# Token work of the next row over five bodies, context low halves in two pieces, and GpSimd's rounding difference in step 3

## The edit

The ten pieces of `norm_tokens` ran in steps 5 to 14 of body 1; they now run in steps 4, 6, 10 and 12 of bodies 1, 2 and 3. The magnitudes and GpSimd's rounding of the two token tiles were both in body 5 (steps 7 and 10, and 8 to 12); they are now in step 6 and steps 7 and 9 of bodies 4 and 5, one tile each. VectorE's low half of each part of the context was one instruction; it is now two, in different steps. ScalarE's high half of the second part moves from step 4 to step 2 of body 6, and the second token transpose `XA1` from step 3 to step 4. GpSimd's difference that ends the rounding of a group's output moves from step 6 to step 3 in every body.

```diff
-ROUND_JOBS = {1: ["XA0"], 3: ["XA1"]}
+ROUND_JOBS = {1: ["XA0"], 4: ["XA1"]}
...
-        CTX_STEPS = {G - 3: (0, 9, 13), G - 2: (1, 4, 6)}
+        CTX_STEPS = {G - 3: (0, 9, (10, 12)), G - 2: (1, 2, (4, 7))}
+        TOKEN_BODIES, TOKEN_STEPS = (1, 2, 3), (4, 6, 10, 12)
+        MAG_BODIES, MAG_STEP, ROUND_STEPS = (4, 5), 6, (7, 9)
...
+                self.more = not (isinstance(b, int) and b == B - 1)
...
-        MAG_STEPS = (7, 10)
...
-                if not self.early() and st == 0:
+                if not self.early():
                     dve.wait_ge(ro_done, self.at)
...
-            def split_ctx(self, part):
+            def split_ctx(self, part, c):
                 c0, c1 = CTX_PARTS[part]
-                self.dve.wait_ge(ctx_hi_done, (self.b + 1) * len(CTX_PARTS) + (part + 1))
-                nc.vector.tensor_tensor(ctx_lo[:, :, c0:c1], ctx_in[:, :, 0:c1 - c0], ctx_hi[:, :, c0:c1], ALU.subtract)\
-                    .then_inc(ctx_split, 1)
+                if c == 0:
+                    self.dve.wait_ge(ctx_hi_done, (self.b + 1) * len(CTX_PARTS) + (part + 1))
+                last = nc.vector.tensor_tensor(ctx_lo[:, c, c0:c1], ctx_in[:, c, 0:c1 - c0], ctx_hi[:, c, c0:c1], ALU.subtract)
+                if c == CK - 1:
+                    last.then_inc(ctx_split, 1)
...
-                normed = first or (g == 1 and not (isinstance(b, int) and b == B - 1))
-                tokens = self.norm_tokens() if normed else iter(())
+                if first or g == TOKEN_BODIES[0]:
+                    self.tokens = self.norm_tokens() if self.more else iter(())
...
-                        if proj and g == G - 2:
-                            self.dve.wait_ge(rq_done, (b + 1) * ST + ST)
+                        if self.more and g - 1 in MAG_BODIES:
+                            self.dve.wait_ge(rq_done, (b + 1) * ST + (MAG_BODIES.index(g - 1) + 1))
                         self.round_outputs(self.at - 1)
...
-                    if attend and k >= 5:
-                        next(tokens, None)
-                    if attend and phase_a and k in MAG_STEPS:
-                        self.token_magnitudes(MAG_STEPS.index(k))
-                    if attend and proj and g in CTX_STEPS and k == CTX_STEPS[g][2] and (phase_a or g == G - 2):
-                        self.split_ctx(CTX_STEPS[g][0])
+                    if attend and g in TOKEN_BODIES and k in TOKEN_STEPS:
+                        next(self.tokens, None)
+                    if attend and self.more and g in MAG_BODIES and k == MAG_STEP:
+                        self.token_magnitudes(MAG_BODIES.index(g))
+                    if attend and self.more and g in CTX_STEPS and k in CTX_STEPS[g][2]:
+                        self.split_ctx(CTX_STEPS[g][0], CTX_STEPS[g][2].index(k))
...
-        ROUND_STEPS = {8: (0,), 9: (1,), 11: (2,), 12: (3,)}
...
-                    if attend and ot and k == 6:
+                    if attend and ot and k == 3:
                         self.round_difference(ro[:], self.at - 1, ro_sum, ro_done)
...
-                    if attend and phase_a and k in ROUND_STEPS:
-                        for n in ROUND_STEPS[k]:
-                            self.round_tokens(n // 2, n % 2)
+                    if attend and self.more and g in MAG_BODIES and k in ROUND_STEPS:
+                        self.round_tokens(MAG_BODIES.index(g), ROUND_STEPS.index(k))
```

More of the change, by code:

```diff
@@ L143, in rest @@
         for g in range(1, G):
-            proj, prep, phase_a = not (last and g >= G - 2), not (last and g == G - 1), not last and g == G - 3
-            engine.body(b, g, Jobs(half, n), prep=prep, proj=proj, phase_a=phase_a)
+            proj, prep = not (last and g >= G - 2), not (last and g == G - 1)
+            engine.body(b, g, Jobs(half, n), prep=prep, proj=proj)
             n += len(sum(body_jobs(True, prep, proj, True, proj and g == G - 2, False), []))
@@ L789, in body @@
                         self.scale_self(*SCALE_STEPS[k])
-                    if attend and proj and g in CTX_STEPS and k == CTX_STEPS[g][1] and (phase_a or g == G - 2):
+                    if attend and self.more and g in CTX_STEPS and k == CTX_STEPS[g][1]:
                         self.split_ctx(CTX_STEPS[g][0])
@@ L1037, in body @@
                 first = phase_a and not attend
-                normed = first or (g == 1 and not (isinstance(b, int) and b == B - 1))
-                tokens = self.norm_tokens() if normed else iter(())
+                if first or g == TOKEN_BODIES[0]:
+                    self.tokens = self.norm_tokens() if self.more else iter(())
                 steps = body_jobs(attend, prep, proj, ot, proj and g == G - 2, pj)
                 if first:
-                    for _ in tokens:
+                    for _ in self.tokens:
                         pass
@@ L1046, in body @@
                     for part in range(len(CTX_PARTS)):
-                        self.split_ctx(part)
+                        for c in range(CK):
+                            self.split_ctx(part, c)
                 for k, names in enumerate(steps):
                     if k == 0 and attend and ot:
-                        if proj and g == G - 2:
-                            self.dve.wait_ge(rq_done, (b + 1) * ST + ST)
+                        if self.more and g - 1 in MAG_BODIES:
+                            self.dve.wait_ge(rq_done, (b + 1) * ST + (MAG_BODIES.index(g - 1) + 1))
                         self.round_outputs(self.at - 1)
@@ L1069, in body @@
                                 break
-                    if attend and k >= 5:
-                        next(tokens, None)
-                    if attend and phase_a and k in MAG_STEPS:
-                        self.token_magnitudes(MAG_STEPS.index(k))
-                    if attend and proj and g in CTX_STEPS and k == CTX_STEPS[g][2] and (phase_a or g == G - 2):
-                        self.split_ctx(CTX_STEPS[g][0])
+                    if attend and g in TOKEN_BODIES and k in TOKEN_STEPS:
[4 more added lines that the diff above has]
+                        self.split_ctx(CTX_STEPS[g][0], CTX_STEPS[g][2].index(k))
                 if attend:
-                    assert next(tokens, None) is None
+                    if g == TOKEN_BODIES[-1]:
+                        assert next(self.tokens, None) is None
                     self.take_outputs(1, g)
```

## The program it belongs to

```python
def _div_clamp_fp8(x, scale):
    y = jnp.clip(x.astype(jnp.float32) / scale, -FP8_MAX, FP8_MAX)
    y = y.astype(jnp.bfloat16).astype(jnp.float32)
    return _fp8_roundtrip(y)
...
x = x + jnp.tanh(g_xattn[0]) * attn(_layernorm(x), ctx)      # attn begins with a second layernorm, ln_w, ln_b
...
q  = _fp8_linear_pertensor(ln_out, wq, wq_scale, q_in_scale)   # k, v, qx the same way, each with its own in_scale
kvx = jnp.einsum('bsi,oi->bso', cond, w_kv_x)                  # cond: the context, 1601 tokens
core = _gqa(q, k, v); xout = _gqa(qx, kx, vx)
catq = _div_clamp_fp8(jnp.concatenate([core, xout], -1), proj_smooth)
return jnp.einsum('bsi,oi->bso', catq, wproj) * (proj_in_scale * proj_w_scale)
```

## Where the time went without the edit

| | before |
|---|---|
| median of the runs | 3532.77 us |
| the profiled execution | 3540.98 us |
| its span in the trace | 3539.1 us |
| TensorE matmul busy | 2889.8 us (82%) |
| VectorE busy | 2882.7 us (81%) |
| ScalarE busy | 2333.7 us (66%) |
| GpSimd busy | 1317.4 us (37%) |
| mean granted TensorE clock | 0.956 |

### Its profile

How to read it: one execution, slowest core, us unless ns; L and a number is a source line. 1 busy time by engine, 2 the same in 40 slices (tenths; PEclk the granted TensorE clock), 3 DMA queues, 4 the chain that set the end, 5 groups by cost and what they waited for, 6 DMA issues and landing times. The chain is left out here.

```text
span 3539.1 us, 82210 instructions
## 1 busy us (share of the span) xinstructions
PE 2889.8 (82%) x27075; PEld 2116.4 (60%) x27075; DVE 2882.7 (81%) x7473; ACT 2333.7 (66%) x6380; POOL 1317.4 (37%) x1438
## 2 busy tenths in 40 slices
PE   0778888787878888787878888787879888998687
PEld 0456666565656666565656666565656666666455
DVE  6688987888878987888878987888978988887533
ACT  2567776676757776676757776676757767776232
POOL 4124443344424443344433443344433433444211
PEclk9899999999999999999999999999999999999799
DMA  5000001000000001000000001000000000000612
GB/s 204 31 9 18 18 27 36 10 18 27 20 25 18 18 27 36 9 18 27 20 25 18 18 27 36 10 18 27 21 25 18 18 27 24 17 18 14 193 60 81
DMA packets 83404, 115.51 MB, mean 33 GB/s; under 512 B 7328, under 2 KB 67616, under 8 KB 82208
## 3 DMA queue, kind: packets, MB, share of 16 engines
q1 hardware_dynamic: 81440, 105.86, 9.4%
q0 software_dynamic: 1536, 4.20, 0.4%
HBM read 83.54 MB, written 26.49 MB: 31 GB/s over the span
## 5 line engine op out<-in xcount | busy, mean ns | idle before, releaser
L1154 POOL TENSOR_TENSOR p_lo<-p_f,p_hi 128x512 f16<-128x512 f32 x448 | 540.0, 1205 | 1611.4 <-ACT p_hi L767 1611.2
L658 PE MATMUL o_ps<-v_hi,p_hi 128*128 128x129 f16 (+1 forms) x3840 | 725.4, 226 | 110.2 <-DVE p_lo L997 80.5
L660 PE MATMUL o_ps<-v_hi,p_lo 128*128 128x129 f16 (+1 forms) x3840 | 721.8, 225 | 0.0
L659 PE MATMUL o_ps<-v_lo,p_hi 128*128 128x128 f16 (+1 forms) x3840 | 721.3, 224 | 0.0
L711 ACT ACTIVATE raw_k<-work 128x256 f32<-128x256 f32 (+1 forms) x448 | 164.6, 367 | 678.1 <-PE work L568 677.4
L766 ACT ACTIVATE p_f<-score 128x512 f32<-128x512 f32 (+1 forms) x960 | 576.6, 601 | 25.6 <-PE score L639 18.1
L767 ACT ACTIVATE p_hi<-score 128x512 f16<-128x512 f32 (+1 forms) x960 | 583.1, 607 | 0.0
L568 PE MATMUL work<-wkv_hi,ctx_hi 128*128 128x256 f16 (+1 forms) x1664 | 465.9, 280 | 109.9 <-DVE selfT_lo L906 66.2
L919 DVE TENSOR_REDUCE mx<-work 128x1 f32<-128x834 f32 x512 | 510.0, 1015 | 15.1 <-PE work L588 13.9
L997 DVE TENSOR_TENSOR p_lo<-p_f,p_hi 128x512 f16<-128x512 f32 (+1 forms) x512 | 477.2, 932 | 48.9 <-ACT p_hi L767 37.5
L658 PEld LDWEIGHTS o_ps<-v_hi,p_hi 128*128 128x128 f16 (+1 forms) x3840 | 384.8, 100 | 173.3 <-DVE p_lo L997 91.4
(11 more groups left out here) (260 smaller groups left out, 6788.7 us busy)
## 6 DMA issues: line engine op xcount, KB each, us to landing
smooth<-inv_smooth SPq DMA_DIRECT2D x64, 256.0 KB, 3.4
piece<-in_w_experts SPq DMA_DIRECT2D x64, 216.0 KB, 3.1
w_split<-piece_hi SPq DMA_DIRECT2D x64, 108.0 KB, 2.7
w_split<-piece_lo SPq DMA_DIRECT2D x64, 108.0 KB, 3.0
ctx_in<-in_ctxT SPq DMA_DIRECT2D x8, 833.0 KB, 4.5
w_stage<-in_w_self SPq DMA_DIRECT2D x8, 768.0 KB, 7.1
ctx_in<-in_ctxT SPq DMA_DIRECT2D x8, 768.0 KB, 4.5
ew_hi<-w_split SPq DMA_DIRECT2D x1, 6048.0 KB, 25.1
```

Of the source, the lines that this page charges most:

```text
L658: nc.tensor.matmul(o, ph, v_hi[0:r, ap, k, :], start=first and j in (0, 3), stop=False, skip_group_check=True)
L659: nc.tensor.matmul(o[:, 0:D], ph, v_lo[0:r, ap, k, :], start=False, stop=False, skip_group_check=True)
L660: last = nc.tensor.matmul(o, pl, v_hi[0:r, ap, k, :], start=False, stop=final, skip_group_check=True)
L1154: nc.gpsimd.tensor_tensor(p_lo[0:r, m % RING, :], p_f[0:r, m % RING, :], p_hi[0:r, m % RING, :], ALU.subtract).then_inc(plo_pool, 1)
```

## On the chip

Faster: a run takes 2.7% less time than it did.

The kernel takes 3439.83 us (median of 3 runs, 3434.96 to 3440.05), against 3532.77 us before: ratio 0.9733, 95% interval 0.9711 to 0.9755.

What follows compares the result with a forecast made beforehand. VectorE and TensorE together were taken to bound the attention part. From 3532.8 us, 87 us saved by spreading once-per-row work and 19 us charged for the moved rounding difference gave 3465 us, range 3410 to 3515.

Steps and rivals of the forecast that it cites:

- The share of the clock: Body 1: 13.7 us more VectorE work but 18.2 us more time, as waiting TensorE ran slower, clock 0.90; body 5 0.91.
- The spread term: Once-per-row pieces spread over bodies 1 to 6: 25 us over plain instead of 37.4, saving 12.4 a row, 87 in seven.
- 37.4 us a row over plain bodies: Bodies 1, 5 and 6 before the change, 62.20, 54.70 and 52.50 us, together 37.4 us over three plain bodies.
- The mis-sized term: GpSimd's rounding difference moved beside step 3's low half, freeing step 7's: charged 0.3 us in each of 64 bodies, 19 us.
- The way to a slower kernel: Held low half costs 1.0 us a body, 64 us; clock falls in bodies 2 to 4, 40 of 87 back: 3557 us; slower 0.09.

## Afterwards

### Why the prediction was right

**The main cause: work that VectorE does once per row was taken out of crowded bodies, so that it holds up TensorE less.** A body is the work of one group in one row, and a plain one takes 44.0 us. With only the ten token pieces put back into one body the kernel took 3482.4 us in place of 3439.8, and with only the two magnitudes put back into one body 3481.4 us. These are 42.5 and 41.6 us; about 12 us of the second are no part of the gain, since that layout leaves bodies 4 and 5 at 100.9 us together, against 99.2 before. So the two account for about 72 of the 92.9 us. The prediction said that the bodies with this work cost more than the work, because TensorE waits and is then granted a lower clock, and that smaller pieces would partly vanish in idle moments. The traces show both: in one row of the traces the body with all ten pieces fell from 63.1 to 50.0 us and TensorE's waits in it from 15.0 to 7.1 us, while its two followers rose by only 1.8 and 1.2 us.

**The share of the clock.** The prediction argued it from a granted clock of 0.90, and it is now shown. With all ten token pieces in one body, 74 added matmuls in front of TensorE's waits, which write what nobody reads, brought the kernel from 3482.4 to 3466.7 us and the clock over that body from 0.91 to 0.98. About 10 of these 15.7 us stand in that body itself, the rest mostly in bodies without added matmuls. So some 10 of the 42.5 us that the spread gives were lost clock. That the rest is VectorE's own work, which finds no idle moment when it all stands in one body, is argued and not shown.

**The work per body counts, not the steps.** With all ten pieces in one body but in steps 4, 6, 10 and 12, those of the new kernel, the kernel took 3479.5 us, within 3 us of the old steps.

**The spread term was a little small.** The prediction had 12.4 us a row saved in the longer bodies, 87 us in seven rows. With the rounding difference put back to its old step 6 in all bodies but two of a row, the kernel took 3440.6 us: the other parts alone give 92 us. The prediction's 37.4 us a row over plain bodies agrees with 37.5 in the mean of seven rows. For bodies 1 to 6 after it estimated 5.5, 3, 2, 2.5, 4.5 and 7.5 us over a plain 44.0 us, 25 in sum; the means, with the difference already in step 3, are 6.1, 1.8, 1.5, 3.3, 3.5 and 7.0, 23.2 in sum. Bodies 2 and 5 were priced too high by 1.2 and 1.0 us, body 4 too low by 0.8.

**The mis-sized term was the rounding difference**, charged with 0.3 us in each of 64 bodies, 19 us. In a plain body that is right: body 7 takes 44.01 us from start to start before (909.84 to 953.85 us) and 44.27 us after (878.96 to 923.23 us). The low half of step 3 grows from 0.69 to 1.50 us, and the small operation behind it gives most of that back (0.77 to 0.18 us). What the prediction left out is the other side: in bodies 2 and 3, with token pieces, the old place of the difference, step 6, costs 0.78 and 0.65 us more than the new one, 10 us in seven rows. Putting it back to step 6 in all bodies but two of a row thus left the kernel 0.8 us away. The forecast missed by 25 us: 5 us too little for the spread and some 20 us too much for the difference, both to the same side.

**The way to a slower kernel** that was named, a full 1.0 us lost on the low half of every body and a lower clock in bodies 2 to 4, did not come: plain bodies lose 0.26 us, and bodies 2 and 3 keep a granted clock of 1.00. Only body 4 shows 0.96, and takes 47.5 us.

**The parts do not add up, and that is part of the answer.** The rounding difference in step 3 alone, on the kernel before, gave 27.5 us (3535.2 to 3507.7); undone in the kernel after, it gave 0.8. In the kernel before it freed a token operation (2.08 to 0.96 us) and the context's low half (2.97 to 1.88 us) from GpSimd, and the context's body also kept its clock (1.00 in place of 0.97 in that row). Once those operations were moved or cut, there was little left to free. Body 6, which holds the context's second part and the token transposes, shows it best. It fell by 1.3 us a row in the mean, 52.3 to 51.0, and it takes 51.0 us also with the difference back in step 6: there the context in two pieces, its earlier high half and the moved transpose do it without the difference. With the difference moved alone and these three as they were, it fell to 50.2 us. So they are not needed in body 6 once the difference is moved; which of the three counts without it was not run and stays open.

### What to carry to other kernels

Work that comes once per outer iteration costs most where all of it stands in one inner iteration: look at the length of each inner iteration against a plain one, and if a long one is longer than its added work, spread the work over several until the engines that follow no longer wait. When the follower is TensorE, count its clock too. And when a large operation of GpSimd is moved, list which VectorE operations stand beside it in every kind of body, not in the plain one alone; test it again after each other change, since its price depends on them.

### What the runs showed of the hardware that was not expected

The same body with the same instructions had two lengths in one execution. Body 4 of the kernel after, in the first row of the attention and in the second:

```profile
349.20:395.00 45.80, 39.47 (x394) 29.40 (x394) 41.24 (x108) 34.17 (x97) 22.44 (x22) 1.00 0.06 17
732.90:780.40 47.50, 41.15 (x394) 30.15 (x394) 40.37 (x108) 34.20 (x97) 22.46 (x22) 0.96 0.06 17
```

The columns are the stretch, its length, the busy time of TensorE, its weight loads, VectorE, ScalarE and GpSimd, then TensorE's granted clock and the DMA share and rate. TensorE's waits are the same in both, the longest 2.2 us, for a low half of VectorE, until 377.35 and 761.09 us. The first kept its clock and took 45.8 us, the second fell to 0.96 and took 47.5 us, with VectorE busy less, not more. The 2.5 us that begin 1.8 us after that wait, in the first row and in the second:

```profile
379.20:381.70 2.50, 2.50 (x28) 2.05 (x27) 2.24 (x10) 1.51 (x7) 0.00 (x0) 1.00 0.00 0
762.90:765.40 2.50, 2.50 (x13) 1.72 (x12) 2.24 (x11) 0.00 (x0) 0.00 (x0) 0.55 0.00 0
```

TensorE is busy throughout in both, with 28 matmuls at a granted clock of 1.00 and 13 at 0.55. Of the seven rows that have a next row six took 47.5 us. So the same wait costs 1.7 us in one row and nothing in another, and a body that looks safe in one window of a trace should be looked at in several rows.

Keeping TensorE busy with matmuls that nobody reads made a kernel faster: with all ten token pieces in one body, 74 added matmuls in each of seven bodies brought it from 3482.4 to 3466.7 us.
